# Attention stage: the split of the row minima on GpSimd, VectorE's table products read from PSUM, the second pass one unit later

### Which function is being tuned?

```python
def _L1_cond_ref(x, prior_mask, prior_indices, prior_index_mask, u_prev, Wq, bq, Wk, bk, Wv, bv, Wo, bo):
    lam = LAMBDA_MAX * jnp.exp(-ALPHA * u_prev.reshape(Bb))
    use_sparse = lam >= SPARSE_THRESHOLD
    scores = jnp.einsum('bhqd,bhkd->bhqk', Q, K) * scale
    prior_bias = jnp.where(prior_mask[:Ss, :Ss], 0.0, -1.0).astype(x.dtype)
    bias = lam[:, None, None, None] * prior_bias[None, None]
    dense_out = jnp.einsum('bhqk,bhkd->bhqd', jax.nn.softmax(scores + bias, axis=-1), V)
    ...
    out = jnp.where(use_sparse[:, None, None, None], sparse_out, dense_out)
    out = out.transpose(0, 2, 1, 3).reshape(Bb, Ss, Dd)
    return out @ Wo.T + bo
```

### Which lines change?

1. `split` moves from VectorE's program to GpSimd's; its tile order there is: at unit 16(G+1)+1, ahead of that step's table products.
2. For the six tiles of a group that VectorE weighs, ScalarE writes the Sigmoid back into its PSUM bank (in place, `s_soft`), and VectorE reads the bank and the table and writes the weighted tile to SBUF. The bank is then emptied by VectorE's product (`ring.plan(..., "dve")`).
3. LAG is 22 instead of 21; `rows`, `closing` and the loads of queries and of parts of the table move by one unit too.
4. In units 10 to 21 TensorE issues three products per unit whose result is not read, into bank 7. The clearing of bank 7 moves behind them.

```diff
@@ -1761,15 +1761,15 @@
     LO = [arena.span(f_space + 1536 + S * j, f_space + 1536 + S * j + S).up(S).bitcast(BF16).rearrange("p (c s) -> p c s", c=2) for j in range(2)]
     SBK, OBK = [0, 2], 7
     NB, NG, NZ = 4, 16, 256
-    LAG, VL = 21, 4
-    NS = NZ + 32
+    LAG, VL = 22, 4
+    NS = NZ + LAG + 11
 
 
     ring = Ring(K.sem("e_filled"), {"act": K.sem("e_emptied_act"), "dve": K.sem("e_emptied_dve")}, [4, 5, 6])
     s_wk = K.sem("e_weights_k")
     s_w, s_w0, s_wq, s_one, s_side, s_hi, s_mid, s_lo = (K.sem("e_" + n) for n in ("weights", "weight", "wq", "one", "side", "high", "mid", "low"))
-    s_sc, s_ttr, s_val, s_ot, s_wp, s_wd = (
-        K.sem("e_" + n) for n in ("scores", "biased", "values", "ot", "weighted_pool", "weighted_dve"))
+    s_sc, s_ttr, s_val, s_ot, s_wp, s_soft = (
+        K.sem("e_" + n) for n in ("scores", "biased", "values", "ot", "weighted_pool", "soft"))
     s_fp = [[K.sem(f"e_parts{o}{c}") for c in range(2)] for o in range(4)]
     s_k6 = [K.sem(f"e_k{j}") for j in range(4)]
     s_q6 = [K.sem(f"e_q{j}") for j in range(3)]
@@ -1807,7 +1807,7 @@
     def closing(s):
 
         for i in range(NB):
-            at, gap = (64 * i + 95, 3) if i < NB - 1 else (64 * i + 92, 1)
+            at, gap = (64 * i + 96, 3) if i < NB - 1 else (64 * i + 93, 1)
             if (s - at) % gap == 0 and 0 <= (s - at) // gap < 4:
                 return i, (s - at) // gap
         return None
@@ -1822,7 +1822,7 @@
         return (s - off) // 16 if s >= off and (s - off) % 16 == 0 and (s - off) // 16 < NG else None
 
     def row_turn(s):
-        return at_group(s, 17)
+        return at_group(s, 18)
 
     def gathered(s):
         return at_group(s, LAG + VL + 18)
@@ -1868,11 +1868,10 @@
 
         w.wait_ge(*ring.emptied(("s", n)))
         w.wait_ge(s_wp, N_BY["pool"][n + 1])
-        w.wait_ge(s_wd, N_BY["dve"][n + 1])
 
     for s in range(NS):
         for n in again(s):
-            ring.plan(("s", n), "act")
+            ring.plan(("s", n), "dve" if weighted_by(n) == "dve" else "act")
         if mask_turn(s):
             ring.plan(("w",) + mask_turn(s), "act")
         if row_turn(s) is not None:
@@ -1959,15 +1958,15 @@
                 w.wait_ge(s_ttr, s)
                 w.wait_ge(*ring.filled(("w", i - 1, t, 1)))
                 get_table(i, t)
-            G = (s + 11) // 16
-            if (s + 11) % 16 == 0 and 3 <= G < NG:
+            G = (s + 10) // 16
+            if (s + 10) % 16 == 0 and 3 <= G < NG:
                 w.wait_ge(*ring.filled(("s", 32 * (G - 3) + 31)))
                 get_q(G)
             if s in (112, 128, 144, 160):
                 g4 = (s - 112) // 16
                 w.wait_ge(*ring.filled(("s", 32 * (4 + g4) + 31)))
                 get_k(1, g4)
-            for kk, at in ((0, 13), (1, 21)):
+            for kk, at in ((0, 14), (1, 22)):
                 if s >= 64 and s % 64 == at and s // 64 < NB:
                     w.wait_ge(*ring.filled(("s", 2 * (s - LAG) - 1)))
                     get_part(s // 64, kk)
@@ -2049,7 +2048,7 @@
         def rows(G):
             b = group(("m", G))
             w.wait_ge(s_wq, 2)
-            w.wait_ge(s_side, G + 2)
+            w.wait_ge(s_side, G + 1)
             for t in range(4):
                 h = e.matmul(PS[0:12, b, P * t:P * t + P], mp[:, t, :], identb, start=True, stop=True)
             h.then_inc(ring.sem, 1)
@@ -2058,8 +2057,7 @@
             b, g4 = G // 8, G % 4
             w.wait_ge(s_ot, G)
             w.wait_ge(*pring.emptied(("V", b, 3)))
-            w.wait_ge(s_one, 2)
-            w.wait_ge(s_side, 1)
+            w.wait_ge(s_one, 4)
             for hl in range(4):
                 n = 32 * G + 4 * k + hl
                 weighted(w, n)
@@ -2096,6 +2094,9 @@
             tiles = again(s)
             if tiles:
                 score_t(tiles[0])
+            if 10 <= s < LAG:
+                prepared(w, [OBK])
+                unread(e, K, OBK, 3)
             if s < NZ:
                 scores(s)
             if tiles:
@@ -2148,6 +2149,9 @@
             key = ("s", n)
             w.wait_ge(s_val, (n - 16) // 4 + 1)
             i = group(key)
+            if weighted_by(n) == "dve":
+                e.activation(PS[:, i, :], PS[:, i, :], ACT.Sigmoid, scale=-1.0).then_inc(s_soft, 1)
+                return
             if weighted_by(n) == "pe":
                 h = e.activation(Pt[n % 16], PS[:, i, :], ACT.Sigmoid, bias=c20, scale=-1.0)
             else:
@@ -2248,6 +2252,38 @@
             w.wait_ge(s_ttr, z - 1)
             e.tensor_tensor_reduce(junk[z % 2], ps, A4[:, t, :], 1.0, 3e38, ALU.add, ALU.min, mr[G % 2][:, z % 16:z % 16 + 1]).then_inc(s_ttr, 1)
 
+        def weigh(n):
+            G, k, _ = tile_of(n)
+            key = ("s", n)
+            w.wait_ge(*ring.emptied(("w", G // 4, 3, 1)))
+            w.wait_ge(s_val, (n - 16) // 4 + 1)
+            w.wait_ge(s_soft, N_BY["dve"][n + 1])
+            e.tensor_tensor(Pt[n % 16], PS[:, ring.bank(key), :], W[G // 4 % 2][:, WI[k], :], ALU.mult).then_inc(ring.into(key), 1)
+
+        def normal(G):
+            key, i = ("g", G), G // 4
+            ov = PS[:, group(key), :].rearrange("p (t h j) -> p t h j", t=4, h=4)
+            own.after(own.step(e.reciprocal(rc, ov[:, :, :, 16])))
+            if i >= 2:
+                w.wait_ge(*ring.filled(("c", i - 2, 1)))
+            e.tensor_tensor(Oc[:, i % 2, :, 64 * (G % 4):64 * (G % 4) + 64].rearrange("p t (h j) -> p t h j", h=4), ov[:, :, :, 0:16],
+                            rc.unsqueeze(3).broadcast_to([P, 4, 4, 16]), ALU.mult).then_inc(ring.into(key), 1)
+
+        added = list(range(3 * TB_, 5 * TB_))
+        prep()
+        for s in range(NS):
+            if s < NZ:
+                biased(s)
+            for n in again(s - 1):
+                if weighted_by(n) == "dve":
+                    weigh(n)
+            if s == LAG + 2:
+                w.wait_ge(s_sc, LAG + 1)
+                e.memset(PS[:, OBK, :], 0.0).then_inc(s_one, 1)
+            if gathered(s) is not None:
+                normal(gathered(s))
+
+    def pool(e, w, own):
         def split(G):
 
             v = mp.rearrange("p t (h j) -> p t h j", j=3)
@@ -2265,47 +2301,18 @@
             G, k, _ = tile_of(n)
             w.wait_ge(*ring.emptied(("w", G // 4, 3, 1)))
             w.wait_ge(*ring.emptied(("s", n)))
-            e.tensor_tensor(Pt[n % 16], Pt[n % 16], W[G // 4 % 2][:, WI[k], :], ALU.mult).then_inc(s_wd, 1)
-
-        def normal(G):
-            key, i = ("g", G), G // 4
-            ov = PS[:, group(key), :].rearrange("p (t h j) -> p t h j", t=4, h=4)
-            own.after(own.step(e.reciprocal(rc, ov[:, :, :, 16])))
-            if i >= 2:
-                w.wait_ge(*ring.filled(("c", i - 2, 1)))
-            e.tensor_tensor(Oc[:, i % 2, :, 64 * (G % 4):64 * (G % 4) + 64].rearrange("p t (h j) -> p t h j", h=4), ov[:, :, :, 0:16],
-                            rc.unsqueeze(3).broadcast_to([P, 4, 4, 16]), ALU.mult).then_inc(ring.into(key), 1)
-
-        added = list(range(3 * TB_, 5 * TB_))
-        prep()
-        for s in range(NS):
-            if s and s % 16 == 0 and s // 16 <= NG:
-                split(s // 16 - 1)
-            if s < NZ:
-                biased(s)
-            for n in again(s - 1):
-                if weighted_by(n) == "dve":
-                    weigh(n)
-            if s == 2:
-                prepared(w, [OBK])
-                e.memset(PS[:, OBK, :], 0.0).then_inc(s_side, 1)
-            if gathered(s) is not None:
-                normal(gathered(s))
-
-    def pool(e, w, own):
-        def weigh(n):
-            G, k, _ = tile_of(n)
-            w.wait_ge(*ring.emptied(("w", G // 4, 3, 1)))
-            w.wait_ge(*ring.emptied(("s", n)))
             e.tensor_tensor(Pt[n % 16], Pt[n % 16], W[G // 4 % 2][:, WI[k], :], ALU.mult).then_inc(s_wp, 1)
 
         K.combined(w, 1)
         for v in V4:
             e.memset(v[:, :, :, 16:17], 1.0).then_inc(s_one, 1)
         e.memset(c20, -20.0).then_inc(s_one, 1)
-        for n in range(2 * NZ):
-            if weighted_by(n) == "pool":
-                weigh(n)
+        for s in range(16, NZ + LAG + 1):
+            if s % 16 == 1 and s // 16 <= NG:
+                split(s // 16 - 1)
+            for n in again(s - 1):
+                if weighted_by(n) == "pool":
+                    weigh(n)
 
     return sp, pe, act, dve, pool
 

```

### Where does the old version spend its time?

The page is one execution under the profiler, slowest core; times in us unless marked ns, Lnnn a source line. Parts: engine busy times, 40 slices in busy tenths (PEclk is TensorE's granted clock), DMA queues, the critical chain, the costliest instruction groups (busy, mean ns, idle before and its releaser), DMA issues.

```text
span 1906.4 us, 33260 instructions
## 1 busy us (share of the span) xinstructions
PE 1762.7 (92%) x13066; PEld 1077.7 (57%) x13066; DVE 1167.3 (61%) x2295; ACT 813.6 (43%) x1657; POOL 898.1 (47%) x1228
## 2 busy tenths in 40 slices
PE   7999999999999977888888888888999999999998
PEld 3567686746667542333333333324777777777766
DVE  5666742433352569999899899843555554445545
ACT  2414132132442234565565565553555553445522
POOL 4342310061211705876776776782545553345512
PEclk9899999999999998998998998999999999999999
DMA  6100003024463790110231111100000000010001
GB/s 185 25 24 4 1 1 138 28 88 133 152 217 121 217 218 6 44 31 27 54 64 41 36 34 47 45 11 23 2 2 2 2 2 2 2 30 2 2 0 45
DMA packets 85030, 100.51 MB, mean 53 GB/s; under 512 B 11198, under 2 KB 69758, under 8 KB 84734
## 3 DMA queue, kind: packets, MB, share of 16 engines
q1 hardware_dynamic: 78618, 86.60, 16.1%
q0 software_dynamic: 3456, 9.44, 1.8%
q10 hardware_dynamic: 2800, 2.34, 0.4%
HBM read 70.31 MB, written 27.26 MB: 51 GB/s over the span
## 4 chain that ended last, share of the span: by engine, by line
PE 76%; DVE 12%; issue 4%; POOL 3%; DMA 2%; ACT 2%; SPq 1%; DVEq 0%; ACTq 0%; POOLq 0%
PE PS L1278 7%; PE PS L2420 6%; PE PS L1287 6%; PE PS L2066 5%; PE PS L2498 5%; PE PS L2025 5%; PE PS L2475 4%; PE PS L2040 4%; PE PS L2425 3%; PE PS L2459 3%; PE PS L614 3%; DVE arena L2249 2%; PE PS L2037 2%; PE PS L706 2%; PE PS L2505 2%
## 5 line engine op out<-in xcount | busy, mean ns | idle before, releaser
L2300 POOL TENSOR_TENSOR arena<-arena 128x512 f32<-128x512 f32 x320 | 425.0, 1359 | 189.9 <-ACT arena L2154 188.8
L2249 DVE CUSTOM_DVE_ANT_0 arena<-PS,arena 128x1024 bf16<-128x1024 f32 x256 | 305.6, 1217 | 51.2 <-PE PS L2025 50.9
L2154 ACT ACTIVATE arena<-PS 128x512 f32<-128x512 f32 x416 | 232.5, 602 | 78.2 <-PE PS L2040 78.2
L2702 POOL TENSOR_SCALAR arena<-arena 128x384 f32<-128x384 f32 (+1 forms) x256 | 142.8, 569 | 253.3 <-DVE arena L2611 253.3
L2583 ACT ACTIVATE arena<-arena 128x385 f32<-128x385 f32 (+1 forms) x256 | 151.4, 594 | 127.2 <-DVE arena L2620 127.2
L2040 PE MATMUL PS<-arena 108*128 108x512 bf16 x512 | 190.5, 398 | 1.9 <-ACT arena L2154 1.9
L2025 PE MATMUL PS<-arena 96*128 96x512 bf16 x512 | 162.6, 400 | 17.1 <-DVE arena L2249 15.9
L2620 DVE CUSTOM_DVE_ANT_0 arena<-PS,arena 128x384 f32<-128x384 f32 (+1 forms) x256 | 123.3, 538 | 53.4 <-PE PS L2462 39.9
L2066 PE MATMUL PS<-arena 128*17 128x512 f32 x1024 | 151.2, 646 | 1.1 <-POOL arena L2300 1.0
L1278 PE MATMUL PS<-arena 128*128 128x512 f32 x320 | 142.4, 602 | 1.7 <-ACT arena L1432 1.0
L2268 DVE TENSOR_TENSOR arena<-arena 128x512 f32<-128x512 f32 x96 | 123.6, 1287 | 17.6 <-ACT arena L2154 17.6
(11 more groups left out here) (358 smaller groups left out, 3246.9 us busy)
## 6 DMA issues: line engine op xcount, KB each, us to landing
arena<-in_L_ffn_W SPq DMA_DIRECT2D x16, 1024.0 KB, 7.7
bias<-arena SPq DMA_DIRECT2D x8, 1024.0 KB, 6.2
arena<-bias SPq DMA_DIRECT2D x16, 512.0 KB, 3.6
parts<-arena SPq DMA_DIRECT2D x24, 256.0 KB, 7.3
arena<-parts SPq DMA_DIRECT2D x96, 64.0 KB, 2.3
arena<-parts SPq DMA_DIRECT2D x48, 128.0 KB, 5.7
ye<-arena SPq DMA_DIRECT2D x7, 512.0 KB, 3.0
ya<-arena SPq DMA_DIRECT2D x7, 512.0 KB, 4.7
```

The lines of the kernel that those rows point to most:

```text
L2154: h = e.activation(Pt[n % 16], PS[:, i, :], ACT.Sigmoid, scale=-1.0)
L2249: e.tensor_tensor_reduce(junk[z % 2], ps, A4[:, t, :], 1.0, 3e38, ALU.add, ALU.min, mr[G % 2][:, z % 16:z % 16 + 1]).then_inc(s_ttr, 1)
L2300: e.tensor_tensor(Pt[n % 16], Pt[n % 16], W[G // 4 % 2][:, WI[k], :], ALU.mult).then_inc(s_wp, 1)
```

### How fast was the old version?

| | us |
|---|---|
| median of 3 runs (lowest, highest) | 1906.01 (1902.35, 1907.42) |
| the profiled execution: time, span | 1908.24, 1906.4 |
| busy in the span: PE, PEld, DVE | 1762.7, 1077.7, 1167.3 |
| busy in the span: ACT, POOL | 813.6, 898.1 |

### What happened to the run time?

The kernel now needs 6.6% more time.

The changed kernel took 2032.18 us (median of 4 runs, 2026.79 to 2035.56) against 1906.64 us for the kernel before in the same comparison: a ratio of 1.0661, 95% interval 1.063 to 1.0691. It is 125.5 us slower. The forecast was 1915 us, with 1955 as the upper end.

What follows compares the result with a forecast made beforehand. VectorE bounded the attention stage before; afterwards a TensorE-VectorE chain through the held bank would. Per group 6.0 us paid against 4.9 saved gives +16 us, less about 7 at the ends: +9, or 1915 us, between 1865 and 1955.

Steps and rivals of the forecast that it cites:

- The side: Whole kernel: slower than the kernel before, with chance 0.48; faster had 0.36, within 0.3% had 0.16.
- The sum: Whole kernel: +16 us over 14.6 groups in which both passes run, about -7 us at the two ends, together +9 us.
- six pairs of eight pay 1.0 us more: Attention stage: six of a group's eight unit pairs lengthen from 3.7 to about 4.7 us, 6.0 us a group.
- the undisturbed chain: Attention stage, a pair of units: transposed, score and value products, minimum and table product, 4.43 us, with handovers about 4.7.
- The waits for the split: Attention stage: TensorE's 4.9 us wait per group while VectorE splits should vanish with the split on GpSimd.
- The duration of the product: VectorE's table product, reading PSUM, should take about 0.69 us instead of 1.29.
- The strongest way to the other side: TensorE gets through the banks without waiting; 16 waits (78 us) go, most pairs keep 3.7 us: about 1835 us; faster 0.36.

### Why was the prediction wrong?

The main cause of the 125 us: VectorE's table product now gives a PSUM bank of the three-bank ring back, and VectorE's program has it behind the next unit's biased minimum, so TensorE stands still until that minimum and the product are done, 148.5 us in all by the records, where it had waited 73.7 us for the split before; after such stops the granted clock drops, and the products that follow are drawn out. With the product put ahead of the minimum and nothing else changed, the kernel took 1799.8 us instead of 2032.18 us.

- **The side was right, and the mechanism.** The prediction said that the first transposed product two units on would wait for the bank, in a chain of about 4.7 us a pair of units. The changed kernel's trace has pairs of just that length: in the middle of the stage six intervals between two table products of VectorE are 4.72 us. The sum put the side by 9 us alone, the small rest of a loss and a saving, with a chance of 0.48 for slower. With the same hold but an SBUF operand the kernel took 2074.62 us, and with the product from PSUM put alone into the kernel before 2060.87 us.
- **The step that failed is the size of the term "six pairs of eight pay 1.0 us more".** It took the undisturbed chain for the mean. Over 13 groups in the middle of the stage the five intervals between VectorE's products that held no split in the kernel before grew by 2.0, 3.1, 1.9, 2.6 and 3.2 us, 12.8 us a group against the 6.0 us of the forecast for all six pairs (two of the five span two pairs). The sixth, in which the split had been, shrank by 3.6 us instead of 4.9 - 1.0 = 3.9. So these groups grew by 9.2 us, and those of the whole stage by 8.3 us, and not by 1.1. 4.7 us was the shortest pair there and not the usual one. Of the 52 intervals of these groups that span a single pair, 9 had nothing extra in TensorE's program and the full clock: 4.7 to 4.9 us. In 12 there were extra products at the full clock: 5.2 to 6.5 us. In 11 the clock was at the lower level for a part, with no extra products: 5.6 to 6.5 us. In 20 there were both: 6.8 to 9.3 us.
- **First part missed: TensorE's other work joins the chain.** While VectorE was the bound, TensorE's other products (the transposes of parts of the table and of the split's rows, those that gather a group's result, and the output projection) ran beside it. Once TensorE waits inside each pair, all that stands in its program between one return of the bank and the next score products lengthens the pair. The sum had only three transposed products, two score products and the value products in it. Between the first and the last split TensorE's idle time went from 528.3 - 445.1 = 83.2 us, most of it the waits for the split, to 653.4 - 505.1 = 148.3 us, nearly all of it waits for the table product: +65 us. The stretch in the kernel before (window and length in us; busy us, with counts, of TensorE's products, its weight loads, VectorE, ScalarE, GpSimd; the granted clock, the DMA share, GB/s), then in the changed kernel:

```profile
722.40:1250.70 528.30, 445.13 (x2478) 166.89 (x2478) 479.76 (x671) 306.33 (x539) 392.71 (x297) 0.90 0.15 39
```

```profile
716.50:1369.90 653.40, 505.09 (x2491) 177.81 (x2489) 356.04 (x598) 312.48 (x538) 379.93 (x368) 0.87 0.12 31
```

- **Second part missed: the clock.** The sum used rows at full clock throughout. In the same stretch the busy time of TensorE rose from 445.1 to 505.1 us, +60 us, for 2478 and 2491 recorded products; with the waits removed by the exchanged order these took 417.9 us. By this count the lower level cost 87 us in the changed kernel and 27 us in the kernel before; the forecast priced neither. The clock's own record gives nearly the same: TensorE was busy at the lower level for 167 us and 66 us of these stretches, and half of that, if every product takes twice as long there, is 84 and 33 us (an estimate). +65 and +60 are the 125 us by which the stretch grew.
- **The waits for the split: right in kind.** The prediction took off 4.9 us a group for them. They went (73.7 us in 16 waits before, 0.5 us after). What was wrong is to take them off in full in a stage that another wait bounds: with the product from PSUM, moving the split (with the lag and the fill) was worth about 2060.87 - 2032.18 = 29 us (two comparisons, 1.082 and 1.0661 of the kernel before; TensorE's waits for the product were 172.6 us with the split on VectorE and 148.5 us without), with the product from SBUF 1905.1 - 1814.82 = 90 us.
- **The duration of the product** was right: 0.69 us expected, 0.685 us measured.
- **"The strongest way to the other side"** gave 1835 us if TensorE found the banks free, as other entries of the ring or VectorE's order might leave slack. The order as written left hardly any, with a wait for 90 of the 96 table products: the table product (`weigh`) stood behind the minimum (`biased`). With the two exchanged TensorE did find the banks free, and the kernel took 1799.8 us. It went below 1835 us, as that figure kept most pairs at 3.7 us; in that kernel the intervals of a single pair are 3.1 to 3.5 us on average.

The clock in the changed kernel, in stretches of 4 us (columns as above):

```profile
1096.00:1100.00 4.00, 4.00 (x27) 1.15 (x20) 2.67 (x6) 2.66 (x6) 2.24 (x2) 1.00 0.00 0
1100.00:1104.00 4.00, 2.29 (x15) 0.92 (x16) 2.30 (x4) 2.23 (x5) 3.62 (x8) 1.00 0.01 2
1104.00:1108.00 4.00, 2.29 (x18) 0.69 (x11) 2.60 (x5) 1.78 (x4) 4.00 (x5) 1.00 0.00 0
1108.00:1112.00 4.00, 4.00 (x19) 1.36 (x18) 1.23 (x2) 1.58 (x4) 2.33 (x2) 0.57 0.08 12
```

TensorE was busy 2.29 us of each 4 us in the two stretches that hold the waits; in the next the mean granted clock is 0.57 of full speed, most of it at the lower level of 1.2 GHz, and TensorE is busy for all of it with products that take longer. Eight value products before the drop and eight in it (start us, us):

```profile
1103.64 1.05 PE L2064 MATMUL PS<-arena 128*17 128x512 f32 x8
...
1109.09 1.91 PE L2064 MATMUL PS<-arena 128*17 128x512 f32 x8
```

The first of the two stretches of 2.29 us has no drop right behind it. The Trainium skill, page "TensorE: Matmul & The Clock Gate", section "Part 1: The HAM clock gate", says that the throttled state is the default and that activity releases it. By that rule stops make products slow as well as late; the trace agrees, a mean granted clock of 0.87 between the first and the last split with the waits and 1.00 in the same part of the kernel with the exchanged order.

What stays open: the fill's unread products and the later lag were not run by themselves, and how the 90 us divide among them and the split isn't known. The 60 us and the 65 us come from modelled ends of products, so their border is rough; their sum isn't. How much each of TensorE's other products and each drop of the clock adds to a pair isn't separated further than by the counts above.

### What carries over to other kernels?

When an operation becomes the one that gives a buffer back, look at what stands ahead of it in its engine's program: here an exchange of two statements on VectorE, an engine with idle time in plenty, turned 2032.18 us into 1799.8 us. When a change makes TensorE wait inside a loop that another engine used to bound, price the loop with everything in TensorE's program and at both levels of its clock, as the undisturbed chain was the shortest pass here (4.7 us) and not the mean. And a wait that goes is worth its length only where no other wait takes its place: here moving the split, with the lag and the fill, was worth 90 us with the product from SBUF and 29 us with the product from PSUM.

### What did the runs show of the hardware that was not expected?

VectorE's product of two SBUF operands varies widely beside GpSimd's products, and the one with a PSUM operand doesn't. No run took GpSimd's work away; what follows is read from the traces. The rows are those of the kernel with the product from SBUF again, and of the one with the exchanged order (min/median/max in ns):

```profile
L2258 DVE TENSOR_TENSOR arena<-arena x96: 686/1044/1836, 732.5 to 1187.0; 128x512 f32<-128x512 f32 x96
```

```profile
L2261 DVE TENSOR_TENSOR arena<-PS,arena x96: 683/686/693, 730.5 to 1171.2; 128x512 f32<-128x512 f32 x96
```

At its shortest the SBUF product takes 0.686 us too; at its longest 1.15 us more, nearly the length of one product of GpSimd (1.27 us). In the kernel with the bank held and the product from SBUF, GpSimd did nothing during 21 of the 96 products, and each of these took 0.686 to 0.691 us; the longest of the others took 1.831 us. The split's operations on 16 columns behave alike: the last of them took 0.19 us on VectorE in the kernel before in the five groups where GpSimd did nothing meanwhile and 1.19 us in the eleven where it did, and 0.23 us on GpSimd each time. The Trainium skill, page "GPSIMD Engine Reference", section "Specifications", says that GpSimd shares its SBUF interfaces with VectorE and that they contend when a VectorE instruction has two SBUF inputs or runs in a two-port mode. These rows agree.

With the order that frees the bank early and the product from PSUM the kernel took 1799.8 us; with the product from SBUF in the old order it took 1814.82 us, and with the product from PSUM in the old order 2032.18 us. The 15 us between the first two are clear of noise (ratios 0.9439 and 0.9516 of the kernel before, with intervals that don't meet), but order and operand differ at once there, and the product from SBUF in the new order was not run. So it isn't shown how much of them the PSUM operand gives.
